# Gram entries of two index pairs in one row: merged under a mask into 16 columns, with five K-tiles of flat weights instead of nine

### What is the reference?

```python
x = layer_norm(dense_t @ Wd.T, gd, bd)                     # 512 x 128
y = layer_norm(jnp.einsum('bnd,ed->bne', sparse_t, Ws), gs, bs)   # 26 gathered rows per sample
y = jnp.einsum('bne,pn->bep', y, Wsi)                      # 26 -> 32
y = layer_norm(y, gsi, bsi)
y = jnp.swapaxes(y, 1, 2)
T = jnp.concatenate([x[:, None, :], y], axis=1)            # 33 x 128 per sample
Z = jnp.einsum('bnd,bmd->bnm', T, T)
Zflat = Z[:, TRIL_I, TRIL_J]                               # 33*32/2 = 528
out = layer_norm(Zflat @ Wl.T, gl, bl)                     # 528 -> 512, 384 of them used
h = jnp.concatenate([out * mask, r_dense_t], axis=1)
h = jnp.maximum(h @ W_top1 + b_top1, 0.0)
h = jnp.maximum(h @ W_top2 + b_top2, 0.0)
y = h @ W_top3
```

### Which lines change?

The Gram matrix of a sample gives a row of 34 columns now (the 32 projected rows, x, and ones), in one PSUM bank per unit. ScalarE copies its columns 16 to 33 to `zq`; VectorE writes columns 0 to 15 over them where a mask `below` is set (`copy_predicated`), so that each row keeps 16 entries which are needed, from one half or the other, and two more for x and the sum. TensorE moves the quadrants with 16 matmuls per unit against 32 columns of the identity (`shuffle`), and two ScalarE copies put the result to `zs` and `zx`. The flat layer then has four K-tiles of `zs` and one of `zx`. Its weights `mw` are assembled from the scaled `wl` inside SBUF by 86 DMAs issued on SyncE, and the first flat layer waits for all of them.

```diff
-        zs = [sb(f"zs{i}", [P, NG, TILE]) for i in range(2)]
+        zq = [sb(f"zq{i}", [P, ZC, GSL]) for i in range(2)]      # ZC = 18, GSL = 8
+        zs = [sb(f"zs{i}", [P, NK, TILE]) for i in range(2)]     # NK = 4 (NG was 8)
+        mw = sb("mw", [P, NK + 1, MAXD])
-        pg = ps("pg", [P, 2, 512])
+        pg = [ps(f"pg{i}", [P, 512]) for i in range(2)]

 # SyncE
             sp.dma_start(w2s[:, :, :], w2).then_inc(ld_w2, 16)
+            sp.wait_ge(setup_a, AS["wls3"])
+            sp.dma_start(mw[0:PR, NK, :], wl[0:PR, 0, :]).then_inc(merged, 16)
+            for r in range(NM):                                  # NM = 16
+                at = PR * ((r + 1) % 4) + NM
+                for q in range(4):
+                    if 4 * (NK - 1) + q > r:
+                        g0 = max(0, (r + 1 - q + 3) // 4)
+                        sp.dma_start(mw[PR * q + r:PR * q + r + 1, g0:NK, :],
+                                     wl[at + 4 * g0 + q:at + NM:4, (r + 1) // 4, :]).then_inc(merged, 16)
+            for n in range(NM):
+                at = PR * ((n + 1) % 4) + n
+                sp.dma_start(mw[PR * (n % 4) + n:PR * (n % 4) + min(n + NM + 1, PR), n // 4, :],
+                             wl[at:PR * ((n + 1) % 4) + min(n + NM + 1, PR), (n + 1) // 4, :]).then_inc(merged, 16)
+                if n < NM - 1:
+                    at = PR * ((n + 1) % 4)
+                    sp.dma_start(mw[PR * (n % 4) + n + NM + 1:PR * (n % 4) + PR, n // 4, :],
+                                 wl[at + n + NM + 1:at + PR, (n + NM + 1) // 4, :]).then_inc(merged, 16)

 # TensorE
-                        mm = pe.matmul(pg[32 * q:32 * q + 32, s, slot * GC:(slot + 1) * GC],
-                                       tt[:, b, 2:YC], tt[:, b, 0:GC], start=True, stop=True)
+                        mm = pe.matmul(pg[u % 2][32 * q:32 * q + 32, slot * YC:(slot + 1) * YC],
+                                       tt[:, b, 0:PR], tt[:, b, :], start=True, stop=True)
+            def shuffle(u):
+                pe.wait_ge(zq_ready, u + 1)
+                if u >= 2:
+                    pe.wait_ge(z_ready, u - 1)
+                    pe.wait_ge(zx_ready, u - 1)
+                out = z_out(u)
+                for q in range(4):
+                    eye = pa("ident")[:, 32 * q:32 * q + 32]
+                    for j in range(4):
+                        n = NK + 1 if j < 2 else NK
+                        mm = pe.matmul(out[32 * j:32 * j + 32, 0:n, q:2 * UR:4], eye,
+                                       zq[u % 2][:, j:j + 4 * n - 3:4, :], start=True, stop=True)
+                mm.then_inc(shuffled, 1)
             def flat_linear(t, part):
...
+                        pe.wait_ge(merged, 16 * N_MERGE)         # N_MERGE = 86, for t == 0
-                for g in range(GP * part, GP * part + GP):
-                    pe.matmul(o_bank(t), zs[t % 2][:, g, :], wl[:, g, :], start=(g == 0), stop=False)
+                for g in FLAT_K[part]:                           # [(0, 1), (2,), (3,), (4,)]
+                    if g == NK:
+                        pe.wait_ge(zx_ready, UPT * (t + 1))
+                    mm = pe.matmul(o_bank(t), zs[t % 2][:, g, :] if g < NK else zx[:, t * TILE:(t + 1) * TILE],
+                                   mw[:, g, :], start=(g == 0), stop=(g == NK))
 # order in TensorE's loop over i: contract(i - 2), then shuffle(i - 5), gram(i - 4); transposes(i), then
 # flat_linear part 0; quadratic(i), then parts 1 to 3. The last tile's flat layer stands behind the loop.

 # ScalarE, per unit (before: z_copies, 20 copies per two units)
+                act.activation(zq[u % 2][:, :, :],
+                               pg[u % 2][:, 0:GSL * YC].rearrange("p (l c) -> p c l", c=YC)[:, NM:YC, :], ACT.Copy
+                               ).then_inc(zq_half, 1)
+                act.activation(dst, z_out(u)[:, 0:NK, :].rearrange("p g (s r) -> p g s r", s=2), ACT.Copy
+                               ).then_inc(z_ready, 1)
+                act.activation(dst, z_out(u)[0:64, NK, :].rearrange("p (s r) -> p s r", s=2), ACT.Copy
+                               ).then_inc(zx_ready, 1)
 # VectorE, per unit
+            def zq_merge(u):
+                dve.wait_ge(zq_half, u + 1)
+                dve.copy_predicated(
+                    zq[u % 2][:, 0:NM, :], below[:, :].unsqueeze(2).broadcast_to([P, NM, GSL]),
+                    pg[u % 2][:, 0:GSL * YC].rearrange("p (l c) -> p c l", c=YC)[:, 0:NM, :]).then_inc(zq_ready, 1)
```

### What did one profiled run look like?

How to read it: one execution, slowest core, us unless ns; L and a number is a source line. 1 busy time by engine, 2 the same in 40 slices (tenths; PEclk the granted TensorE clock), 3 DMA queues, 4 the chain that set the end, 5 groups by cost and what they waited for, 6 DMA issues and landing times.

```text
span 212.4 us, 4418 instructions
## 1 busy us (share of the span) xinstructions
PE 167.0 (79%) x1769; PEld 114.9 (54%) x1769; DVE 105.5 (50%) x232; ACT 112.5 (53%) x294; POOL 104.6 (49%) x113
## 2 busy tenths in 40 slices
PE   0455786999483983999989599998959989399885
PEld 0344274546262552457868254778736458284584
DVE  0869631546832681529478170874826272560310
ACT  2007112307689799207968941499697059670021
POOL 7778777777777777777777777700000000000000
PEclk9999999999997599799999979999997999969969
DMA  5744444541111111111111111100000000000000
GB/s 186 254 124 117 122 111 118 131 148 25 26 33 28 25 28 25 30 26 28 25 34 29 23 28 25 28 9 0 3 0 5 0 3 0 3 0 0 0 3 0
DMA packets 6374, 9.57 MB, mean 45 GB/s; under 512 B 2257, under 2 KB 2513, under 8 KB 6354
## 3 DMA queue, kind: packets, MB, share of 16 engines
q1 hardware_dynamic: 3026, 5.88, 8.6%
q0 software_dynamic: 3328, 3.41, 8.4%
HBM read 9.28 MB, written 0.00 MB: 44 GB/s over the span
## 4 chain that ended last, share of the span: by engine, by line
PE 33%; ACT 25%; POOL 19%; issue 14%; DVE 6%; DMA 2%; SPq 0%; ACTq 0%; POOLq 0%; DVEq 0%
POOL emb L266 19%; ACT zs L607 17%; PE po L380 11%; PE pv L380 3%; PE pw L324 3%; PE pv L345 3%; PE pg L360 2%; ACT zx L609 2%; ACT sq L594 2%; DVE vary L759 2%; DVE tt L769 2%; PE pq L304 2%; PE po L432 1%; PE po L382 1%; PE pw L412 1%
## 5 line engine op out<-in xcount | busy, mean ns | idle before, releaser
L266 POOL DMA_INDIRECT emb<-table,idx x104 | 101.9, 980 | 31.8 <-issue 31.4
L607 ACT ACTIVATE zs<-pg 32x128 f32<-32x128 f32 x120 | 46.3, 385 | 3.6 <-PE pg L360 2.0
L759 DVE TENSOR_REDUCE vary<-sq 128x16 f32<-128x512 f32 x32 | 20.5, 681 | 32.2 <-ACT sq L594 32.1
L324 PEld LDWEIGHTS pw<-sel,emb 128*128 128x128 f32 x128 | 22.8, 222 | 10.5 <-issue 8.2
L594 ACT ACTIVATE sq<-pv 128x512 f32<-128x512 f32 x32 | 17.4, 595 | 17.9 <-PE pv L345 17.7
L380 PE MATMUL po<-wl,zs 128*128 128x512 f32 x48 | 24.3, 656 | 3.2 <-ACT zx L609 3.2
L324 PE MATMUL pw<-sel,emb 128*128 128x192 f32 (+4 forms) x128 | 25.5, 351 | 0.0
L304 PE MATMUL pq<-g,embt 128*128 128x128 f32 x104 | 18.7, 328 | 5.6 <-ACT embt L577 5.5
L769 DVE TENSOR_TENSOR tt<-pv,invy 128x512 f32<-128x512 f32 x32 | 20.6, 686 | 0.5
L304 PEld LDWEIGHTS pq<-g,embt 128*128 128x128 f32 x104 | 15.5, 225 | 8.2 <-ACT embt L577 7.5
L345 PE MATMUL pv<-wt,wvf 64*128 64x512 f32 x64 | 18.1, 648 | 0.0
(11 more groups left out here) (119 smaller groups left out, 209.7 us busy)
## 6 DMA issues: line engine op xcount, KB each, us to landing
wl<-wlt SPq DMA_DIRECT2D x8, 256.0 KB, 2.8
emb<-table,idx POOLq DMA_INDIRECT x104, 2.5
w1s<-w SPq DMA_DIRECT2D x5, 256.0 KB
b_sb<-pack_b SPq DMA_DIRECT2D x1, 648.5 KB, 4.8
dts<-denset SPq DMA_DIRECT2D x1, 512.0 KB, 6.0
w2s<-w SPq DMA_DIRECT2D x1, 512.0 KB, 3.5
a_sb<-pack_a SPq DMA_DIRECT2D x1, 439.5 KB, 3.7
wds<-wdt SPq DMA_DIRECT2D x1, 128.0 KB, 5.2
```

The source lines that it names most:

```text
L266: pool.indirect_dma_start(emb[:, k, :], None, table, bass.IndirectOffsetOnAxis(ap=idx[:, k:k + 1], axis=0)).then_inc(gathered[u], 16)
L324: mm = pe.matmul(pw[(t * UPT + mm_) % 2][:, (lo - UR * mm_) * PR:(hi - UR * mm_) * PR], lhs, sel[:, c, lo - b0:hi - b0, :].rearrange("p j ...
L607: act.activation(dst, src, ACT.Copy)
L759: dve.tensor_reduce(vary[u % 2][:, s * UR:(s + 1) * UR], sq[:, s, :].rearrange("p (b q) -> p b q", q=PR), AX.X, ALU.add).then_inc(vary_rea ...
```

### How long did it take before?

| | us |
|---|---|
| median of 3 runs (lowest, highest) | 212.69 (211.99 to 213.68) |
| the profiled execution's own time | 214.17 |
| its span in the profile | 212.4 |
| TensorE matmul busy (share of span) | 167.0 (79%) |
| ScalarE busy | 112.5 (53%) |
| VectorE busy | 105.5 (50%) |
| GpSimd busy | 104.6 (49%) |
| chain that ended last, by engine | PE 33%, ACT 25%, POOL 19%, issue 14%, DVE 6% |
| mean granted TensorE clock | 0.944 of full |

### What did the forecast say?

The first flat layer waits for SyncE's 86 loads, then TensorE works mostly at its own limit: 111 + 112 = 223 us, or 104 + 112 = 216 with cheaper small issues; taken 219 us, 80% range 208 to 228.

### Did it help?

The edit cost 16.0% of the run time.

| | before | changed |
|---|---|---|
| median us (lowest to highest) | 212.72 (211.99 to 213.68) | 246.72 (245.62 to 248.2) |
| ratio to before, 95% interval | | 1.160 (1.152 to 1.167) |
| profiled span | 212.4 | 244.9 |
| TensorE matmul busy | 167.0 | 156.0 |
| ScalarE busy | 112.5 | 69.9 |

The kernel is 16% slower, although ScalarE has lost 43 us of busy time and TensorE 11 us. The slices of the page of the changed kernel (40 of 6.1 us each) show where the time lies: TensorE, VectorE and ScalarE stand still for eight to nine slices, and only GpSimd's gathers and SyncE's issues go on.

A forecast was written before the change was run, and what follows sets the result against it.

The forecast's parts named there:

- That the stall decides: At the first flat layer TensorE stands still in order, some 25 us; later units wait, with 112 us of work left.
- What the rest of the change gains: From the first flat layer on, 129 us become about 112: 36 us per tile, then about 22 and 18.
- When the loads are ready: SyncE's 86 loads start about 69.3 us, issue 0.46 us apart (40 us), end near 109; the last lands near 111.
- The way to the other side: Small issues under half the row's cost, merged weights by about 88 us: 88 + 112 = about 200 us; faster by over 1%: 0.2.

### Why was the prediction right in its way and short in its size?

**Main cause.** The forecast was 219 us, with a range from 208 to 228; measured were 246.7, beside 212.7 before. The change is slower because the first flat layer waits for 86 small DMAs that SyncE issues one by one: TensorE stands for 50.8 us in front of it, and the layer starts at 134.7 instead of 83.6 us. With 5 loads from HBM in place of the 86, and all compute instructions kept (it leaves out the merging and scaling of the weights), the kernel took 195.9 us, 9% less than before; with the 86 loads and the wait added to the kernel before, and its Gram path kept, the span was 262.5 instead of 212.4 us. Both put the price of the loads at 50 us.

**That the stall decides: right.** The prediction said that TensorE takes its instructions in order, that all later units wait behind the first flat layer, and that the gathered rows piling up would not help since TensorE has its own work to do. The rest behind the flat layer was 110.2 us with the 51 us stall and 111.6 us without it, and the 1.4 us between them lie in the last stretch, at a granted clock of 1.00 and 0.91: nothing is caught up.

**What the rest of the change gains: right, and in size with some help of the clock.** The prediction had 36, 36, 22 and 18 us from flat layer to flat layer and to the end, 112 in sum; measured were 36.8, 33.9, 23.1 and 16.5, 110.2 in sum, against 128.8 before. About 2 of the 18.6 us between these sums are clock: with the same stall put into the kernel before, 126.8 us followed it, so the new path gains 16.6 us, and the prediction had 17. The last stretch shows the luck in it: 16.5 us at full clock, but 18.0 and 19.8 us in two other runs of the same compute instructions with a granted clock of 0.91 and 0.83. ScalarE's busy time fell from 112.5 to 69.9 us, and its Gram copies, which made 17% of the chain of the kernel before, are all but gone from it; the 16 matmuls for the quadrants took 0.48 us a unit, where 0.45 was estimated. Part of the first of these spans went to the clock: from 90 to 135 us, with TensorE idle, the granted clock was 0.50 of full (the 1.2 GHz level), and the first four passes behind the stall took 3.75 us, where they took 1.98 us at the next tile. The stall isn't the only thing that lowers it there, since with the 86 loads gone these passes took 3.34 us at the same place, at a granted clock of 0.59 (82 to 86 us). The Trainium skill, "TensorE: Matmul & The Clock Gate", section "What's actually happening", has these two levels, 1.2 GHz for an engine that was idle and 2.4 GHz for a busy one, and the trace agrees.

**When the loads are ready: the step that failed.** The prediction took 0.46 us from issue to issue "whatever they carry" and 2 us to land, which gave 111 us, and it put the small issues, if anything, cheaper. They began as forecast (at 69.8 us for 69.3), but had steps of 0.677 us, and the flat layer followed the start of the last issue by 7.4 us. The 23.8 us that were missing are:

- 18.6 us of issues: 86 steps of 0.677 us are 58.2 us, and 86 of 0.46 were 39.6. The rows that the price was read from were loads from HBM to all 128 partitions; these loads copy inside SBUF, in odd shapes. Two runs share out the cause, and they don't add up to one: with 86 loads of 16 partitions the step was 0.657 us with the source in SBUF and 0.487 us with the source in HBM, which would put 14.6 us on the source (86 x 0.17). But with the kernel's own 86 shapes read from HBM the issues became only 10 us shorter, since 38 of the 54 single-row loads, which gather two to four strided rows into one partition, took 0.56 to 0.69 us from either, but for the first. So the contiguous loads are dear by their source, and for the strided ones the shape alone is enough.
- 4.7 us behind the last issue: 6.7 from its end to the flat layer, and 2 were forecast (from its start it was 7.4 us). That was a backlog: with the loads of up to 17 partitions issued first, and those of one partition last, the flat layer followed the last issue's start by 2.2 us, and with 86 loads of 16 partitions by 2.0 us. The Trainium skill, "DMA: Bandwidth & Descriptors", section "Why a DMA increments its semaphore by 16 and not by 1", says that a DMA is spread over the largest number of engines up to 16 that divides the outer size of both its sides; by that rule 17 rows all go to one engine, and 16 rows to 16. The trace agrees as far as it can: its packet records don't name the engine, but at the end of the 86 loads the 2 KB packets ran about one at a time, 84 ns each.
- 0.5 us of a later start.

**The way to the other side.** The prediction gave 200 us for issues at under half the price. Such issues exist: 0.24 us for a few contiguous rows from HBM. But with all 86 shapes read from HBM the first flat layer still started at 127.5 us, as most single-row loads stayed at 0.6 us and the transfers of 17 rows queued up. The 195.9 us of the run with 5 loads are not that side reached either, since these 5 loads bring weights that are neither merged nor scaled; no run here brought the right ones so quickly.

**How to see it beforehand.** The range was built around one price, said to hold whatever an issue carries. The trace of before already spoke against that: SyncE's issues took 0.33 us for the slices of `wl` (256 KB each), 0.43 us for `b_sb` (648.5 KB) and 0.63 us for `dts` (512 KB), so the price went with something other than the bytes.

```profile
2.14 0.43 SPq L226 DMA_DIRECT2D b_sb<-pack_b  x1
3.56 0.63 SPq L229 DMA_DIRECT2D dts<-denset  x1
```

At 0.63 us and the 0.05 us between issues, 86 loads are 58 us, which is what they took, though that this one row comes so near may be chance. A row of the same kind (inside SBUF, odd numbers of rows) did not exist there; then the high end of the range should have been open, since the price counts 86 times: 0.2 us more per issue are 17 us.

### What carries over to other kernels?

A wait of an in-order engine on a row of small DMAs is priced as number times issue step, plus landing: here 86 x 0.67 + 7 = 65 us, of which only the 14 us up to the old start of the layer were hidden. It follows, though no run here tried it in a kernel that computes the function, that one should rearrange weights with few, wide loads, or while the issuing engine has slack ahead of the first use; before merging rows to save K-tiles, one should count the DMAs that build them. A change can be right in its steady part (129 to 110 us here) and lose by its one-time part (51 us), so sum both before trying it, and where it loses, replace the one-time part alone to see what is under it.

### What did the runs show of the hardware?

- An issue on SyncE's queue took 0.59 us (median of 84) for a copy of 16 partitions inside SBUF and 0.42 us for the same copy from HBM. Contiguous rows from HBM went down to 0.24 us. Loads of three strided rows into a single partition took mostly 0.64 to 0.69 us, from either.
- When loads of 17 rows were issued faster than they drained (from HBM, 0.25 us each, with another of some 0.3 us between), later issues grew to as much as 1.45 us and the last load landed 10.5 us behind its issue: a queue that drains slowly reads here as the cause of the held-up issues, which no run shows apart. From 111 to 126 us its 2 KB packets ran about one at a time (0.94 to 1.04 in flight on average), 84 ns each.
- The same 434 matmuls of one tile kept TensorE busy for 35.6 us at a mean granted clock of 0.94 and for 33.3 us at 1.00.
- `copy_predicated` from PSUM on 128x128 took 0.28 us, and 32 passes with a 128x32 stationary, spread over the four column quadrants, 0.48 us.
